# Rotary partner by a swapped copy instead of a third projection, and k's rows written once

**Trace summary.** How to read it: one execution, slowest core, us unless ns; L and a number is a source line. 1 busy time by engine, 2 the same in 40 slices (tenths; PEclk the granted TensorE clock), 3 DMA queues, 4 the chain that set the end, 5 groups by cost and what they waited for, 6 DMA issues and landing times.

```text
span 436.8 us, 9103 instructions
## 1 busy us (share of the span) xinstructions
PE 375.6 (86%) x3361; PEld 202.1 (46%) x3361; DVE 334.8 (77%) x560; ACT 245.8 (56%) x469; POOL 222.3 (51%) x387
## 2 busy tenths in 40 slices
PE   4934996999998999999999999998999899999702
PEld 4612453455544454555454555454545454543402
DVE  7852874367799788978897889876997789776384
ACT  1230065567575676757666767665766665678300
POOL 9200033344466645774568447853676427547552
PEclk9985589799999999999999999999999999999855
DMA  7168236341653056415741374137522640001000
GB/s 235 49 165 196 76 73 156 67 114 51 161 113 97 5 145 150 100 50 131 160 99 51 88 189 116 51 75 166 116 63 62 158 100 25 3 3 51 3 25 24
DMA packets 31517, 41.07 MB, mean 94 GB/s; under 512 B 4080, under 2 KB 28016, under 8 KB 29168
## 3 DMA queue, kind: packets, MB, share of 16 engines
q1 hardware_dynamic: 31472, 40.48, 37.9%
HBM read 25.40 MB, written 14.68 MB: 92 GB/s over the span
## 4 chain that ended last, share of the span: by engine, by line
PE 62%; DVE 12%; DMA 10%; POOL 7%; issue 4%; ACT 3%; SPq 1%; POOLq 0%; DVEq 0%
PE o_ps L593 16%; PE sq_ps L542 14%; PE sk_ps L567 13%; DMA q_stack<-maxT 6%; DVE neg_max L847 5%; PE sq_ps L546 5%; PE misc L486 3%; POOL r_odd L1204 2%; ACT probs L743 2%; DMA q_stack<-q_rows 2%; PE misc L518 2%; PE misc L509 2%; PE misc L443 2%; DVE t_q L950 1%; PE misc L498 1%
## 5 line engine op out<-in xcount | busy, mean ns | idle before, releaser
L743 ACT ACTIVATE probs<-sk_ps 128x512 f32<-128x512 f32 x320 | 185.6, 596 | 100.4 <-PE sk_ps L567 97.5
L847 DVE TENSOR_REDUCE neg_max<-sq_ps 128x2 f32<-128x1024 f32 (+2 forms) x192 | 195.8, 1039 | 57.9 <-PE sq_ps L546 57.7
L542 PE MATMUL sq_ps<-k_stack,q_stack 72*128 72x512 bf16 (+3 forms) x512 | 119.9, 315 | 22.5 <-DMA q_stack<-q_rows 13.2
L567 PE MATMUL sk_ps<-q_stack,k_stack 128*128 128x512 bf16 (+3 forms) x512 | 118.4, 304 | 10.0 <-DMA q_stack<-maxT 7.5
L593 PE MATMUL o_ps<-probs,v_aug 128*32 128x256 f32 (+1 forms) x1536 | 102.9, 356 | 0.4 <-POOL probs L1132 0.4
L546 PE MATMUL sq_ps<-neg_mask,ident_bf 128*128 128x128 bf16 (+2 forms) x352 | 89.1, 253 | 0.0
L542 PEld LDWEIGHTS sq_ps<-k_stack,q_stack 72*128 72x128 bf16 x512 | 47.6, 101 | 85.5 <-issue 39.3
L1132 POOL TENSOR_SCALAR_AFFINE_SELECT probs<-probs 128x512 f32<-128x512 f32 x64 | 41.3, 645 | 81.7 <-ACT probs L743 81.5
L567 PEld LDWEIGHTS sk_ps<-q_stack,k_stack 128*128 128x128 bf16 x512 | 43.6, 98 | 49.6 <-issue 17.1
L593 PEld LDWEIGHTS o_ps<-probs,v_aug 128*32 128x32 f32 x1536 | 32.4, 108 | 40.0 <-issue 32.0
L1092 POOL TENSOR_SCALAR max_parts<-neg_max 128x16 bf16<-128x16 f32 x32 | 6.5, 204 | 79.5 <-DVE neg_max L847 79.0
(11 more groups left out here) (150 smaller groups left out, 421.0 us busy)
## 6 DMA issues: line engine op xcount, KB each, us to landing
k_stack<-k_rows SPq DMA_DIRECT2D x16, 576.0 KB
q_stack<-q_rows SPq DMA_DIRECT2D x48, 192.0 KB
k_rows<-c_parts SPq DMA_DIRECT2D x24, 192.0 KB, 3.2
k_rows<-e_parts SPq DMA_DIRECT2D x24, 192.0 KB, 3.2
xT<-in_xT_dram SPq DMA_DIRECT2D x8, 256.0 KB, 3.2
x_res<-in_x_dram SPq DMA_DIRECT2D x8, 256.0 KB, 3.0
out_dram<-out_sb SPq DMA_DIRECT2D x7, 256.0 KB, 3.7
probs<-in_downT_dram SPq DMA_DIRECT2D x3, 512.0 KB, 6.5
```

What stands on the lines that cost most here:

```text
L542: pe.matmul(bank[:, i * width:(i + 1) * width], q[0:STACK, h, qb * P:(qb + 1) * P], k[0:STACK, h, 0:width], start=(i == 0), stop=False, sk ...
L567: mm = pe.matmul(ps_t[:, col:col + T - kb * P], k[:, h, kb * P:(kb + 1) * P], q[:, h, kb * P:T], start=True, stop=True, skip_group_check=True)
L743: nc.scalar.activation(probs[g % 2][:, s // 2, half:half + T], sk_ps[s % 2][:], ACT.Exp, scale=SCALE).then_inc(exp_ready, 1)
L847: nc.vector.tensor_reduce(dst, src, AX.X, ALU.max, negate=True).then_inc(sq_taken, 1)
```

**Old kernel.**

- median of three runs: 440.43 us (435.07 to 441.71)
- profiled execution: 438.51 us, span 436.8 us, granted clock 0.933
- PE busy: 375.6 us (86%)
- DVE busy: 334.8 us (77%)
- ACT busy: 245.8 us (56%)
- POOL busy: 222.3 us (51%)
- DMA: 41.07 MB, mean 94 GB/s
- chain that ended last: PE 62%, DVE 12%, DMA 10%, POOL 7%, issue 4%

**Task.**

```python
def rope(x, cos, sin):                      # pairs (2i, 2i+1)
    rot = stack((-x[..., 1::2], x[..., 0::2]), -1).reshape(x.shape)
    return x * cos + rot * sin

def attn(x):                                # x (8, 512, 128), 16 heads, 8 wide
    q_lat, k_lat, v_lat = (x @ W).reshape(b, t, 16, 64)      # for q, k, v
    q = concat([q_lat @ Wq_up_c, rope(q_lat @ Wq_up_e)], -1) # 4 plain + 4 rotary
    k = concat([k_lat @ Wk_up_c, rope(k_lat @ Wk_up_e)], -1)
    att = softmax(causal(q @ k.T / sqrt(8)))
    return (att @ (v_lat @ Wv_up)) @ Wc

def ffn(x):   # both sides rounded in blocks of 32 to an FP6 grid, times a scale
    return mx_quantise(x) @ mx_quantise(weight).T + bias

x = layernorm(x + attn(x))
out = layernorm(x + ffn(x))
```

**Modification.** The third projection goes. `projE` moves from slot (0, 7) to (2, 1); ScalarE copies the bank twice, 64 partitions at a time, with the halves exchanged, so the columns of the rotary weight and the rows of the tables are put in an order in which partners lie 64 partitions apart. VectorE's product with the cosine moves from (0, 8) to (2, 3) and waits for the copies. Each of q's and k's parts is written to DRAM once; the repetition that k needs is made by the reads, as q's was.

```diff
-    return [(0, 1, "xqT"), (0, 3, "ffn"), (0, 5, "mT"), (0, 7, "projE"), (0, 10, "oT"),
+    return [(0, 1, "xqT"), (0, 3, "ffn"), (0, 5, "mT"), (0, 10, "oT"),
             (1, 1, "yT"), (1, 3, "attn"), (1, 5, "mT"), (1, 7, "projC"),
-            (2, 2, "projR"), (2, 5, "mT"), (2, 7, "v"), (2, 10, "oT"),
+            (2, 1, "projE"), (2, 5, "mT"), (2, 7, "v"), (2, 10, "oT"),
...
-                sp.dma_start(dst(q_rows[par]), src(0)).then_inc(written, 16)
-                for i in range(PARTS):
-                    sp.dma_start(dst(k_rows[par][:, i]), src(1)).then_inc(written, 16)
...
+                for s, rows in enumerate((q_rows, k_rows)):
+                    sp.dma_start(rows_of(rows[par], 0, DE), c_parts[par][64 * s:64 * (s + 1), :, :]) \
+                      .then_inc(c_written, 16)
...
+                for s, rows in enumerate((q_rows, k_rows)):
+                    for two in range(2):
+                        p0 = 64 * two + 32 * s
+                        sp.dma_start(rows_of(rows[par], DE + 2 * two, 2), e_parts[par][p0:p0 + 32, :, :]) \
+                          .then_inc(e_written, 16)
...
-                sp.dma_start(k_stack[par][0:STACK, heads, :].rearrange("p h t -> p (h t)"), k_src) \
-                  .then_inc(half_placed[half], 16)
...
+                q_src = q_rows[par].rearrange("i d c -> (i d) c")[:, cols].unsqueeze(0) \
+                                   .to_broadcast([PARTS, PLAIN_ROWS, HALF * T])
                 for j in range(PARTS):
                     r = j * PLAIN_ROWS
-                    sp.dma_start(q_stack[par][r:r + PLAIN_ROWS, heads, :].rearrange("p h t -> p (h t)"), q_src) \
+                    k_src = k_rows[par][j][:, cols].unsqueeze(0).to_broadcast([PARTS, DH, HALF * T])
+                    sp.dma_start(k_stack[par][r:r + PLAIN_ROWS, heads, :].rearrange("p h t -> p (h t)"), k_src) \
                       .then_inc(half_placed[half], 16)
+                sp.dma_start(q_stack[par][0:STACK, heads, :].rearrange("p h t -> p (h t)"), q_src) \
+                  .then_inc(half_placed[half], 16)
...
+            def swap_halves(bank):
+
+                nc.scalar.activation(e_swap[0:64, :], bank[64:128, :], ACT.Copy)
+                nc.scalar.activation(e_swap[64:128, :], bank[0:64, :], ACT.Copy).then_inc(e_swapped, 1)
...
-                        if (g, s) == (2, 3) and is_later(b + 2):
-                            act.wait_ge(bank_ready["projR"], b + 3)
-                            reached(act, e_sin_ready, b)
-                            nc.scalar.activation(r_sb[:], misc[:], ACT.Copy).then_inc(bank_taken["projR"], 1)
+                        if (g, s) == (2, 2) and is_later(b + 2):
+                            act.wait_ge(bank_ready["projE"], b + 3)
+                            reached(act, e_sin_ready, b + 2)
+                            swap_halves(misc)
...
-                        if (g, s) == (0, 8) and is_later(b + 2):
-                            dve.wait_ge(bank_ready["projE"], b + 3)
+                        if (g, s) == (2, 3) and is_later(b + 2):
+                            dve.wait_ge(e_swapped, b + 3)
                             reached(dve, e_rot_ready, b + 2)
                             nc.vector.tensor_tensor(e_cos[:], misc[:], cos_sb, ALU.mult) \
                               .then_inc(bank_taken["projE"], 1)
```

More of the change, by code:

```diff
@@ L53 @@
 HALF = H // 2
-ROW_WRITES = 1 + PARTS
-HALF_READS = PARTS + 1
+C_WRITES = 2
+E_WRITES = 4
+HALF_READS = 1 + PARTS
 TWO_ONES = 1.0 + 0x3F80 / 2 ** 23
@@ L94, in use_count @@
     n = GROUPS * b + g
-    return {"projC": b + 3, "projE": b + 3, "projR": b + 3, "v": b + 2,
+    return {"projC": b + 3, "projE": b + 3, "v": b + 2,
             "yT": b, "attn": b, "xqT": b - 1, "ffn": b - 1, "mT": n + 2, "oT": 2 * b + g // 2}[what]
@@ L104, in use_happens @@
         return is_group(n - 1)
-    if what in ("projC", "projE", "projR"):
+    if what in ("projC", "projE"):
         return is_later(b + 2)
@@ L164, in build @@
         e_cos = sb("e_cos", [P, T])
-        r_sb = sb("r_sb", [P, T])
+        e_swap = sb("e_swap", [P, T])
         e_sin = sb("e_sin", [P, T])
@@ L207, in build @@
         up_sb = sb("up_sb", [P, 2 * 3 * DE * 2 + 2 * DH])
-        w_cer = sb("w_cer", [P, 3, C])
+        w_ce = sb("w_ce", [P, 2, C])
         w_v = sb("w_v", [P, C])
@@ L217, in build @@
         q_rows = nc.dram_tensor("q_rows", (2, PARTS, DH, H * T), BF16).ap()
-        k_rows = nc.dram_tensor("k_rows", (2, PARTS, PARTS, DH, H * T), BF16).ap()
+        k_rows = nc.dram_tensor("k_rows", (2, PARTS, DH, H * T), BF16).ap()
         sq_ps = [ps(f"sq_ps{i}", [P, 2, T]) for i in range(2)]
@@ L224, in build @@
         misc = ps("misc", [P, T])
-        first_banks = [(sk_ps[0][:], sk_ps[1][:], sq_ps[0][:, 0, :]),
-                       (sq_ps[0][:, 1, :], sq_ps[1][:, 0, :], sq_ps[1][:, 1, :])]
+        first_banks = [(sk_ps[0], sk_ps[1]), (sq_ps[0][:, 1, :], sq_ps[1][:, 0, :])]
         last_yT = [sq_ps[0][:, h, 0:T // 2] for h in range(2)]
@@ L233, in build @@
         mT_ps = misc[0:PARTS * HG * TB, 0:P // 2].bitcast(BF16)
-        uses = ["projC", "projE", "projR", "v", "yT", "attn", "xqT", "ffn", "mT", "oT"]
+        uses = ["projC", "projE", "v", "yT", "attn", "xqT", "ffn", "mT", "oT"]
         bank_ready = {u: sem(f"{u}_ready") for u in uses}
@@ L256, in build @@
         c_parts_ready = sem("c_parts_ready")
+        e_swapped = sem("e_swapped")
         e_sin_ready = sem("e_sin_ready")
@@ L328, in _ @@
             sp.dma_start(xT[0][:], xT_dram[0]).then_inc(xT_loaded, 16)
-            sp.dma_start(rotary_sb[:], rotary).then_inc(w_loaded["rotary"], 16)
+            for two in range(2):
+                sp.dma_start(rotary_sb[64 * two:64 * (two + 1), :, :].rearrange("p k t -> p (k t)"),
+                             rotary.rearrange("(sf two h) k t -> two sf h (k t)", two=2, h=H)[two]) \
+                  .then_inc(w_loaded["rotary"], 16)
             load_down(2, w_loaded["v"])
@@ L334, in _, with rows_of @@
             sp.dma_start(bias_sb[:], ffn_b.partition_broadcast(P)).then_inc(w_loaded["late"], 16)
[L336 to L342, removed]
-                sp.dma_start(dst(q_rows[par]), src(0)).then_inc(written, 16)
-                for i in range(PARTS):
-                    sp.dma_start(dst(k_rows[par][:, i]), src(1)).then_inc(written, 16)
+            def rows_of(rows, row, count):
+                return rows[:, row:row + count, :].rearrange("i d (h t) -> (d h) i t", t=T)
             def write_plain(b, par):
@@ L350, in write_plain @@
                 settle(sp, settled)
-                write_rows(par, c_parts[par], 0, c_written)
+                for s, rows in enumerate((q_rows, k_rows)):
+                    sp.dma_start(rows_of(rows[par], 0, DE), c_parts[par][64 * s:64 * (s + 1), :, :]) \
+                      .then_inc(c_written, 16)
             def write_rotary(b, par):
@@ L355, in write_rotary @@
                 settle(sp, settled)
-                write_rows(par, e_parts[par], DE, e_written)
+                for s, rows in enumerate((q_rows, k_rows)):
+                    for two in range(2):
+                        p0 = 64 * two + 32 * s
+                        sp.dma_start(rows_of(rows[par], DE + 2 * two, 2), e_parts[par][p0:p0 + 32, :, :]) \
+                          .then_inc(e_written, 16)
             def place_half(b, par, half):
                 if half == 0:
-                    sp.wait_ge(c_written, 16 * ROW_WRITES * (b + 1))
+                    sp.wait_ge(c_written, 16 * C_WRITES * (b + 1))
                     settle(sp, settled)
-                    sp.wait_ge(e_written, 16 * ROW_WRITES * (b + 1))
+                    sp.wait_ge(e_written, 16 * E_WRITES * (b + 1))
                     settle(sp, settled)
@@ L368, in place_half @@
                 cols = slice(HALF * half * T, HALF * (half + 1) * T)
-                q_src = q_rows[par].rearrange("i d c -> (i d) c")[:, cols]
-                k_src = k_rows[par].rearrange("j i d c -> (j i d) c")[:, cols]
-                sp.dma_start(k_stack[par][0:STACK, heads, :].rearrange("p h t -> p (h t)"), k_src) \
-                  .then_inc(half_placed[half], 16)
+                q_src = q_rows[par].rearrange("i d c -> (i d) c")[:, cols].unsqueeze(0) \
+                                   .to_broadcast([PARTS, PLAIN_ROWS, HALF * T])
                 for j in range(PARTS):
                     r = j * PLAIN_ROWS
-                    sp.dma_start(q_stack[par][r:r + PLAIN_ROWS, heads, :].rearrange("p h t -> p (h t)"), q_src) \
+                    k_src = k_rows[par][j][:, cols].unsqueeze(0).to_broadcast([PARTS, DH, HALF * T])
+                    sp.dma_start(k_stack[par][r:r + PLAIN_ROWS, heads, :].rearrange("p h t -> p (h t)"), k_src) \
                       .then_inc(half_placed[half], 16)
+                sp.dma_start(q_stack[par][0:STACK, heads, :].rearrange("p h t -> p (h t)"), q_src) \
+                  .then_inc(half_placed[half], 16)
             def step(b, par):
```

(62 more changed lines are left out.)

**After the run.** Run time went up by 16.7%.

The kernel after takes 511.1 us in the median (510.42 to 511.39, four runs), against 437.75 us (434.95 to 441.71) for the kernel before in the same comparison: a ratio of 1.1668, 95% interval 1.1599 to 1.1738. It is 73 us slower. The ratios and their intervals take fast runs alone: beside the experiments a few runs of the kernel before, at 444 to 447 us, were in a slower state of the chip, and they still stand in its median of 438.3 us there. The profiled execution has a span of 509.5 us in place of 436.8, and a granted clock of 0.876 in place of 0.933.

What follows compares the result with a forecast made beforehand. TensorE was taken to set the pace in groups 0 and 1, VectorE in group 2. Minus 5.5, plus 5 times 0.9, minus 1 (first batch), plus 1 (prologue) gave about minus 1 us: 439 us, range 433 to 444.

Steps and rivals of the forecast that it cites:

- the reads start 0.7 us earlier: Rotary rows' DMA in the loop: with half the bytes written, the reads were expected to be released 0.7 us earlier.
- the 0.91 us: Group 0, on the chain: the one projection that the change takes off the path, 0.91 us.
- the same 3.69 us: Maxima's DMA in the loop: it queues behind the reads of the rotary rows for 3.69 us.
- The prediction's strongest way to a slower kernel: Group 2: maxima's DMA still holds it, copies and product fall on the path, 452 us; slower by over 2%: chance 0.08.
- Its single prices: Swap in group 2: ScalarE's two copies 1.2 us, if 64 partitions cost the 0.60 us of 128; VectorE's cosine product 0.68 us.
- 0.2 us a batch: Group 2: VectorE's product waits for ScalarE's two copies, estimated to leave VectorE idle for another 0.2 us.
- the 5.5 us of the forecast: Loop, six of eight batches: TensorE gains at most 5.5 us from the projection removed in group 0.
- minus 1 us: Whole kernel: the sum of all terms, about minus 1 us, no change; chance 0.80 of within 2%.

**Why the prediction was wrong.**

It was forecast that nothing would change, 439 us and at most 444; the kernel after took 511.1 us, against 437.75 us for the kernel before.

**The main cause.** The new reads of `q_stack` and `k_stack` make the repetition by a leading dimension of three, and a DMA of that shape keeps only three of the sixteen DMA engines busy: during the reads the busy share of the DMA engines fell from 0.74 to 0.19, the packets under way from twelve to three, and the rate from 177 to 79 GB/s, for the same bytes. The small DMA that carries the maxima is issued behind these reads, and TensorE's key scores wait 71.1 us for it in place of 7.5 us. The kernel before with the row handling alone changed took 512.13 us; with the swap alone it took 442.07 us, beside 438.3 us for the kernel before.

That it is the shape and not the repetition was shown with the kernel before and k's rows as they were, 72 different ones, in a buffer with a gap. With these read in one DMA as three times 24 rows the kernel took 511.08 us, and the share fell to 0.18; with these read in three DMAs of 24 rows it took 443.17 us, with a share of up to 0.82. The Trainium skill has this rule on its page "DMA: Bandwidth & Descriptors", in the sections "Why a DMA increments its semaphore by 16 and not by 1" and "Rules for kernel authors": the number of engines is the largest, up to sixteen, that divides the size of the slowest dimension (those of size 1 left out) on both sides, so that a leading broadcast of c copies confines the DMA to at most c engines. The trace agrees: 0.19 is 3 of 16, with three packets under way.

**The step that failed.** The prediction held that the DMA would get slightly better. It spoke of the writes alone: they halve, so the reads start 0.7 us earlier, and this "only keeps the 0.91 us from being lost". The reads were left out of the sum, as if a DMA's time followed from its bytes. The maxima were taken to need the same 3.69 us behind them; in the batch looked at they needed 11.43 us. No term of the sum stood for this, and it is nearly the whole result: the wait for the maxima grew by 63.6 us over the kernel.

**The writes.** That the halved writes let the reads start sooner was right in direction, too small in size. From the first issue of the rotary writes to the first of the reads it took 5.47 us before (197.88 to 203.35) and 3.38 us after (177.05 to 180.43): 2.1 us, not 0.7.

**The way to slower.** The prediction's strongest way to a slower kernel named the right place, the maxima's DMA that holds group 2, but took the hold at its old length and charged only the copies and the product of the swap, 11.3 us over six batches, for 452 us. The hold itself grew, to as much as 10.8 us in one batch, and a second one came in front of group 3, since the maxima of that group are issued behind the reads of the second half.

**The swap.** Its single prices held: the two copies of 64 partitions took 0.60 and 0.59 us, as one of 128 does, and the product with the cosine 0.69 us. Its balance did not. VectorE's wait for the copies had been estimated at 0.2 us a batch; with the swap alone it came to 4.1 us in six batches. The projections in the loop took TensorE 5.9 us less in that run (20.5 to 14.6), near the 5.5 us of the forecast, and the time did not follow: it rose by 1.05% (0.18 to 1.92%), where the whole change had been put at minus 1 us. TensorE's weight loads waited 7.8 us longer there for VectorE's row maxima (37.4 against 29.6) and 1.5 us longer for the maxima's DMA (11.8 against 10.3). That run kept the threefold writes, so what the earlier reads give beside the swap was not measured.

**What stays open.** With k's rows written once and repeated by separate DMAs of eight rows the kernel took 479.67 us; with the swap alone and eight different rows read in each DMA it took 494.84 us. So the repeated rows are not what is slow there. Too few engines are hardly the whole of it either: in a window of the second, twelve or more packets were under way in three quarters of the time, but an 8 KB packet took 0.84 us in place of 0.53. Whether the eight rows, their spread over the engines or the nine DMAs make them slow was not tried. Nor was it tried whether the maxima would pass the reads on another queue.

**What to carry to other kernels.**

Before a DMA's access pattern is changed, look at the count of its slowest dimension, not only at its bytes: three there cost 73 us of 438 here, with or without a repetition. In a window of a profile where one kind of transfer runs alone, the DMA share times sixteen tells how many engines it keeps busy: 0.19 gave three here, 0.74 twelve. A small DMA that an engine waits for is exposed to the rate of the large one issued ahead of it; look there first when that one is changed.

**What was not expected of the hardware.**

Few engines were each faster here than many. With three engines 79 GB/s makes some 26 GB/s for each; before, 177 GB/s at a share of 0.74, or 11.8 engines, makes 15; with eight different rows in a DMA, 110 GB/s at 0.70, or 11.2 engines, makes 10. The runs do not show why. So a busy DMA engine is not one at its peak, and the share has to be read beside the rate.

The stall costs more than its length, since the granted clock falls in it. Two windows of the kernel after, the stall's end and what follows (length, then PE, PEld, DVE, ACT and POOL busy, granted clock, DMA share, GB/s):

```profile
193.00:199.00 6.00, 0.01 (x1) 0.02 (x1) 0.00 (x0) 0.00 (x0) 3.15 (x7) 0.72 0.19 76
199.00:205.00 6.00, 6.00 (x36) 2.32 (x40) 2.17 (x4) 2.82 (x5) 0.00 (x0) 0.71 0.20 83
```

```profile
198.99 0.61 PE L570 MATMUL sk_ps<-q_stack,k_stack 128*128 128x512 bf16 x1 [8.16 <-DMA q_stack<-maxT]
```

The last line is TensorE's timeline: the first matmul after the idle 8.16 us takes 0.61 us, where the same one took 0.39 us ahead of the stall; from 205 to 210 the granted clock was 1.00 again. Over the kernel TensorE was busy for 380.1 us, against 366.5 us with the swap alone, which makes the same matmuls with as many on record: 13.6 us more, at a mean granted clock of 0.876 in place of 0.923.
